# Keys projected once, diagonals built later, and a tile's scores masked and maximised in three parts

## The chip, the cores and the metric

The kernel runs on one core of one Trainium2 chip. The time is device microseconds of one execution; the median of several executions counts. The engines are named as the profile names them: PE (TensorE), PEld (its weight loads), DVE (VectorE), ACT (ScalarE), POOL (GpSimd) and SP (SyncE, which issues most DMAs).

## What is computed

A decoder layer on x of 2048 tokens by 256: a state-space block, cross-attention to 1601 context rows, and a mixture of experts, each behind a layer norm and added to x. The change touches the first two.

```python
# x + ssm(layernorm(x)):
xz = x @ W_in;  x_proj, z = split(xz)
x_conv = silu(depthwise_conv4(x_proj) + conv_b)
dt_in, B = split(x_conv @ W_x);  dt = softplus(dt_in @ W_dt + b_dt)
h = h * exp(dt * A) + dt * B * x_conv          # 2048 steps, 512 x 16 states
y = (h.sum(states) + x_conv * D) * silu(z);  out = y @ W_out
# x + attention(layernorm(x), context), one head of width 256:
q = xn @ Wq.T + bq;  k = ctx @ Wk.T + bk;  v = ctx @ Wv.T + bv
scores = q @ k.T / 16;  scores = where(mask == 0, -1e10, scores)
out = softmax(scores) @ v
```

## The kernel before

**Scan stage** (`scan_block`). The 2048 tokens are four quarters of 512 columns. The state of 512 x 16 is cut into 64 row blocks of 128, so there are 256 scan instructions of 128x512 on DVE (L612), numbered t. For each, POOL makes the input product b_in (L303, L307), ACT the decay exp(dt A) in PSUM (L503, up to NDA = 5 ahead), and PE sums the states by four matmuls per four scans (`add_states`, L817 and L820). Every 16 scans DVE multiplies by silu(z) (`gate`, L562), once PE has summed.

The first quarter's front part is written out by hand ahead of scan 0: `normal(0)` and the W_in products on PE (L653), the four-tap convolution on ACT and DVE (L451, L585), SiLU on ACT (L456), `small_product` (L688), the step sizes (L698, L592, L594, L551, L553), and DMAs that spread dt and u over partitions. POOL builds the diagonal matrices conv_d (L281) and skip_d (L286) with which PE convolves later quarters and adds x D, and pick_b (L289).

The front parts of later quarters and the preparation of attention are laid between the scans by slot numbers: quarter q's slot k stands at t = 64 (q - 1) - 22 + k. `PE_PREP` and `ACT_PREP` list the slots at which PE makes preparation n (`prepare`) and ACT copies it out of one of two PSUM banks; PE waits for the copy of n - 2. The preparations are the transposed Wv, the transposed context c_all (8), wqk = Wq' Wk (L773), fold (bias terms, L778 to L783), the values v_all (7, L808), the low parts of the context c_lo (8, L800, L801), and the first query tile. c_hi is a rounded copy of c_all.

**Attention** (`attend_and_route`), 16 tiles of 128 queries. fp32 operands are split in a high and a low part of fp32r, and a product is three matmuls (`products`, L1540). In `step(i)` PE does, in this order: transposes of p of tile i-1, groups 0 and 1 (L1557), transposes for the router's input (L1583), the scores of bank 0, transposes of p groups 2 and 3, transposes of the next normalised tile (L1631), the scores of banks 1 to 3 (bank 3 has 66 columns and is made with c_end in fp32, L1571), the product of the next query with wqk (L1638), and p times v of tile i-1 (39 matmuls). Every fourth step the router's logits follow (L1594), two steps later its ranks.

ACT copies p_hi (L1146), the query parts (L1166, L1171, L1175), and makes the exponential (L1196). DVE makes p_lo (L1270), adds the tile before to x_res (L1393), then copies the scores under the mask in two parts (L1405), multiplies xn2 with fold for the bias of the query (L1408), takes the maximum (L1411) and makes nb, the exponential's bias (L1414, L1416), then q_lo (L1419) and the moments of a coming tile. POOL fills sc with the value of masked places (L1099) and makes the deviations of coming tiles. SP loads the mask of tile i once tile i-2 is masked. `masked`, `scores_ps`, `q_ready` and `qb_ready` are the semaphores between them.

## Time and profile before

| what | us |
|---|---|
| median of 3 executions (732.65 to 734.26) | 733.09 |
| the profiled execution | 735.9 |
| its span | 734.2 |
| PE busy | 631.2 (86%) |
| DVE busy | 590.9 (80%) |
| POOL busy | 475.9 (65%) |
| ACT busy | 437.9 (60%) |

The scan stage lies between 47 and 387 us, attention between 392 and 605, routing and experts behind it. A row of a timeline gives start and duration in microseconds, engine, line, operation, names, shapes, the number of instructions, and in brackets how long the engine had been idle and what released it.

### The profile page before, as it was taken

To read this page: it belongs to the slowest core of one execution; us is meant where nothing else is said; L and a number is where in the kernel's file an instruction comes from. 1 tells how busy PE (TensorE), PEld (TensorE's weight loads), DVE (VectorE), ACT (ScalarE), POOL (GpSimd) and SP (SyncE) were. 2 spreads that over 40 slices of the span, in tenths; PEclk is the share of its full clock that TensorE was granted. 3 is DMA by queue.
4 is the path that set the end of the run, shared out by engine and by line. 5 is a ranking of instruction groups with operands and counts; after the bars stand their busy time and mean duration, and the time that the engine had idled before them with its cause. 6 is when DMAs were issued, how large, how long until landed. Compare 5 with 4: busy or idle time off the path is not lost. (4 is left out here: it accounts for less than half of the span.)

```text
span 734.2 us, 10529 instructions
## 1 busy us (share of the span) xinstructions
PE 631.2 (86%) x3166; PEld 402.5 (55%) x3166; DVE 590.9 (80%) x1040; ACT 437.9 (60%) x790; POOL 475.9 (65%) x393
## 2 busy tenths in 40 slices
PE   8769869996599964578976999999999989999993
PEld 5333213341234310045535898999998974588872
DVE  6687999999999999999896776767888778344456
ACT  3566997797897898666863454544545431344440
POOL 4169899999999999999763333332445337245652
PEclk9889988999799995598989999999999999999998
DMA  7082445535144556843315844542524024445654
GB/s 187 32 201 54 92 113 116 115 76 129 39 110 106 116 115 148 222 107 77 85 52 159 254 130 137 181 134 79 187 88 143 34 65 149 128 130 166 196 183 144
DMA packets 61621, 91.35 MB, mean 124 GB/s; under 512 B 13589, under 2 KB 46552, under 8 KB 61566
## 3 DMA queue, kind: packets, MB, share of 16 engines
q1 hardware_dynamic: 53134, 77.11, 39.7%
q0 software_dynamic: 3936, 8.72, 3.3%
q10 hardware_dynamic: 4496, 4.85, 2.0%
q8 instruction: 27, 0.44, 0.3%
q14 instruction: 28, 0.23, 0.1%
HBM read 36.54 MB, written 22.62 MB: 81 GB/s over the span
## 5 line engine op out<-in xcount | busy, mean ns | idle before, releaser
L612 DVE TENSOR_TENSOR_SCAN h<-ps,hlast,b_in 128x512 f32<-128x512 f32 x256 | 306.0, 1260 | 9.3 <-ACT ps L503 6.3
L307 POOL TENSOR_TENSOR b_in<-rep,b_rep 128x1024 f32<-128x1024 f32 x126 | 293.8, 2365 | 12.7 <-DVE h L612 12.3
L503 ACT ACTIVATE ps<-rep,neg_a 128x512 f32<-128x512 f32 x256 | 171.4, 684 | 37.7 <-DVE h L612 37.5
L820 PE MATMUL ps<-h,pick 128*32 128x512 f32 x512 | 78.8, 698 | 31.5 <-DVE h L612 31.3
L1135 POOL DMA_INDIRECT rows_by_token<-yt,yrow x46 | 45.0, 978 | 46.3 <-ACT yt L1247 22.8
L653 PE MATMUL ps<-xnT,w_in 128*128 128x512 f32 x128 | 62.1, 634 | 8.8 <-ACT xnT L360 5.5
L1270 DVE TENSOR_TENSOR p_lo<-ps,p_hi 128x512 fp32r<-128x512 f32 x64 | 35.1, 591 | 36.1 <-ACT p_hi L1146 36.0
L1540 PE MATMUL ps<-v_hi,p_hi 128*128 128x256 f32 x208 | 60.1, 289 | 1.2 <-DVE x_res L1393 1.2
L1540 PE MATMUL ps<-v_lo,p_hi 128*128 128x256 f32 x208 | 58.6, 282 | 0.0
L1540 PE MATMUL ps<-v_hi,p_lo 128*128 128x256 f32 x208 | 58.3, 280 | 0.0
L820 PEld LDWEIGHTS ps<-h,pick 128*32 128x32 f32 x512 | 11.1, 115 | 79.5 <-DVE h L612 69.1
L1146 ACT ACTIVATE p_hi<-ps 128x512 fp32r<-128x512 f32 x64 | 30.0, 516 | 37.5 <-PE ps L1557 37.5
L653 PEld LDWEIGHTS ps<-xnT,w_in 128*128 128x128 f32 x128 | 24.9, 203 | 46.3 <-issue 33.5
L1749 PE MATMUL ps<-w_exp,xT 128*128 x184 | 43.7, 380 | 0.0
L668 PE MATMUL ps<-xp,conv_d 128*128 128x512 f32 x96 | 43.6, 599 | 0.0
L1116 POOL TENSOR_TENSOR attn_rstd<-attn_mv,eps 128x1 f32<-128x1 f32 x14 | 4.1, 292 | 58.8 <-DVE attn_mv L1263 58.8
L1540 PE MATMUL ps<-c_hi,q_hi 128*128 128x512 f32 x96 | 40.9, 426 | 0.8 <-PEq L126 0.8
L1108 POOL TENSOR_TENSOR rstd3s<-mv3s,eps 128x1 f32<-128x1 f32 x16 | 3.6, 223 | 57.7 <-DVE mv3s L1399 57.7
L1540 PEld LDWEIGHTS ps<-v_hi,p_hi 128*128 128x128 f32 x208 | 39.1, 188 | 1.4 <-DVE x_res L1393 1.4
L1092 POOL DMA_INDIRECT rows_by_block<-xn,pos x32 | 32.3, 1010 | 11.2 <-issue 10.5
L1171 ACT ACTIVATE q<-ps,fold 128x128 f32<-128x128 f32 x30 | 9.4, 364 | 50.2 <-PE ps L1638 50.2
L1540 PEld LDWEIGHTS ps<-v_hi,p_lo 128*128 128x128 f32 x208 | 39.3, 189 | 0.0
(268 smaller groups left out, 1361.4 us busy)
## 6 DMA issues: line engine op xcount, KB each, us to landing
rep<-dt_u SPq DMA_DIRECT2D x248, 128.0 KB, 2.4
mask_sb<-in_mask_BxSxS_ik_dram SPq DMA_DIRECT2D x16, 800.5 KB, 4.7
xt<-rows_by_block SPq DMA_DIRECT2D x23, 258.0 KB, 2.8
rows_by_block<-pad SPq DMA_DIRECT2D x4, 1032.0 KB, 9.4
rows_by_token<-pad ACTq DMA_DIRECT2D x4, 1024.0 KB, 6.3
yb<-rows_by_token SPq DMA_DIRECT2D x6, 512.0 KB, 4.8
w_exp<-L_ffn_expert_gate_w_dram SPq DMA_DIRECT2D x15, 128.0 KB, 4.4
w_exp<-n_L_ffn_expert_up_w_dram SPq DMA_DIRECT2D x15, 128.0 KB, 4.2
```

The lines of the kernel that those rows point to most:

```text
L307: pool.tensor_tensor(b_in[:, (t - 1) % NB:(t - 1) % NB + 2, :], u_rep[:, n % 2, j - 1:j + 1, :], b_rep[q % 2][:, g, :].unsqueeze(1).to_bro ...
L503: act.activation(psA[:, t % NDA, :], dt_rep[:, n % 2, j, :], ACT.Exp, scale=neg_a[:, k:k + 1]).then_inc(exp_ready, 1)
L612: dve.tensor_tensor_scan(h[:, QC * (s % NH) + j, :], psA[:, t % NDA, :], b_in[:, t % NB, :], hlast[:, k:k + 1], ALU.mult, ALU.add).then_in ...
L653: last = pe.matmul(out, w_in[:, n, part * DI + m * P:part * DI + (m + 1) * P], xnT[:, n, :], start=(n == 0), stop=(n == KE - 1))
L668: last = pe.matmul(psF[:, m % 2, :], conv_d[:, m, n, :], xp[:, m, n:n + CH], start=(n == 0), stop=(n == NTAP - 1))
L820: last = pe.matmul(psY[32 * j:32 * j + 32, :], pick[:, :], h[:, QC * (s % NH) + j, :], start=False, stop=(g == NG - 1))
L1092: pool.indirect_dma_start(xs_dram[:, :], bass.IndirectOffsetOnAxis(ap=pos[:, t, k:k + 1], axis=0), xn3[:, t, :], None, bounds_check=NTILE ...
L1135: pool.indirect_dma_start(y_dram[:, :], bass.IndirectOffsetOnAxis(ap=yrow[:, 2 * s + a:2 * s + a + 1], axis=0), yt[:, s % YT, a, :], None, ...
L1146: act.activation(p_hi[:, a:b, :], psP[g % 2][:, 0:(b - a) * P], ACT.Copy).then_inc(pthi_ready, 1)
L1270: dve.tensor_tensor(p_lo[:, a:b, :], psP[g % 2][:, 0:(b - a) * P], p_hi[:, a:b, :].bitcast(F32), ALU.subtract).then_inc(ptlo_ready, 1)
L1540: mm = pe.matmul(out, stat[a], mov[b], start=first and n == 0, stop=last and n == 2)
L1749: last = pe.matmul(psG[i % 2][:, a * 2 * FI:(a + 1) * 2 * FI], xT[:, i % 2, cols], w_all[:, ds(e, 1), wcols].rearrange("p a n -> p (a n)") ...
```

## The change

In the scan stage: conv_d and skip_d are built once the first convolution is done, pick_b before; x's small product stands one slot later; fold, c_end and the separate c_hi copies go. Wq's rows lose their mean and gain bq / 256 (`centre_query`), and the normalised tile becomes xhat + 1, so that the bias of q comes out of the product itself. The keys are projected once: wqk times the context, with q times bk as an extra column 1601, in four banks of 402 columns, each in a high and a low part. There are 34 preparations instead of 28, in other slots.

In attention: the transposed xn2 is itself the query, so the per-tile product with wqk and its copies go. Scores are 24 matmuls of 402 columns. They are masked in three parts (banks 0 and 1, bank 2, bank 3), the maximum is taken in two (three banks, then the last), and sc's column 1601 takes the place of qb. SP, PE and ACT wait on the new counts of `masked` and `scores_ps`; where PE waited for q_ready it waits for qlo_ready.

```diff
-PE_PROJ, PE_Z, PE_XS, ... = (27, 28, 30, 33), (36, 37, 39, 40), 40, ...
+PE_PROJ, PE_Z, PE_XS, ... = (27, 28, 30, 33), (36, 37, 39, 40), 41, ...
-PREPS = 28
-PE_PREP = (34, 35, 36, 38, 39, 40, 44, 45, 46, 48, 49, 50, 52, 53, 54, 55, 56, 57, 59, 60, 62, 63, 64, 65, 66, 67, 68, 70)
-ACT_PREP = (41, 42, 43, 44, 45, 46, 47, 48, 49, 53, 54, 55, 57, 58, 59, 61, 62, 65, 67, 68, 69, 70, 71, 72, 73, 74, 75, 77)
-POOL_NEXT, ACT_NEXT, ACT_HIGH = 40, 51, (55, 57, 60, 63)
+PREPS = 34
+PE_PREP = (36, 37, 38, 39, 40, 42, 43, 44, 45, 46, 48, 49, 50, 51, 52, 54, 55, 56, 57, 58, 60, 61, 62, 63, 66, 68, 69, 70, 71, 72, 73, 74, 75, 76)
+ACT_PREP = (42, 43, 44, 45, 46, 47, 48, 49, 50, 51, 54, 55, 56, 57, 58, 60, 61, 62, 63, 64, 66, 67, 68, 69, 70, 72, 73, 74, 75, 76, 78, 79, 80, 81)
+POOL_NEXT, ACT_NEXT, ACT_CENTRE = 40, 51, 40
+SW = 4 * 402
+QB = SK
+SB = SW // NGRP
...
             inverse_deviation(0)
+            pool.wait_ge(pick_ready, 1)
+            pool.tensor_copy(pick_b[:, :, :], ...).then_inc(pick_ready, 1)
             inverse_deviation(1)
-            pool.wait_ge(xn_ready, 2)
+            pool.wait_ge(conv_done, KM)
             pool.wait_ge(s_conv, 16 * 2)
             pool.tensor_tensor(conv_d[:, :, :, :]...
             pool.tensor_tensor(skip_d[:, :, :], ...
-            pool.wait_ge(pick_ready, 1)
-            pool.tensor_copy(pick_b[:, :, :], ...).then_inc(pick_ready, 1)
...
+                        pool.tensor_scalar(next_shift[:, 0:2], next_shift[:, 0:2], -1.0, 1.0, ALU.mult, ALU.add).then_inc(next_shifted, 1)
...
+            def centre_query():
+                act.wait_ge(w_here, 48)
+                act.wait_ge(b_here, 48)
+                for a in range(KE):
+                    last = act.activation(w_raw[:, 0, a, :], w_raw[:, 0, a, :], ACT.Identity, accum_out=w_sum[:, a:a + 1])
+                last.then_inc(w_summed, 1)
+                act.wait_ge(w_summed, 1)
+                for a in range(KE):
+                    last = act.activation(w_sum[:, a:a + 1], w_sum[:, a:a + 1], ACT.Identity, bias=bq[:, a:a + 1], scale=-1.0)
+                last.then_inc(w_summed, 1)
+                act.wait_ge(w_summed, 2)
+                act.activation(w_sum[:, :], w_sum[:, :], ACT.Copy, scale=1.0 / DM).then_inc(w_summed, 1)
+                act.wait_ge(w_summed, 3)
+                for a in range(KE):
+                    last = act.activation(w_raw[:, 0, a, :], w_raw[:, 0, a, :], ACT.Identity, bias=w_sum[:, a:a + 1])
+                last.then_inc(w_centred, 1)
...
+                elif n >= K_FIRST:
+                    s, m, low = key_part(n)
+                    cols = slice(s * SB, (s + 1) * SB)
+                    if low:
+                        pe.wait_ge(minus_ready, 1)
+                        last = pe.matmul(out[:, 0:SB], minus[:, :], c_hi[:, m, cols], start=False, stop=True, skip_group_check=True)
+                    else:
                         for k in range(KE):
-                            last = pe.matmul(out[:, m * P:(m + 1) * P], wqk[:, k, m * P:(m + 1) * P], xqT[:, k, :],
-                                             start=(k == 0), stop=(k == KE - 1))
-                elif n >= LO_FIRST:
...
-                    pe.matmul(out[:, 0:b - a], ident[:, :], c_all[:, k, a:b], start=True, stop=False)
-                    last = pe.matmul(out[:, 0:b - a], minus[:, :], c_hi[:, k, a:b], start=False, stop=True)
+                            last = pe.matmul(out[:, 0:SB], wqk[:, k, m * P:(m + 1) * P], c_all[:, k, cols], start=(k == 0), stop=False,
+                                             skip_group_check=True)
...
-    SPLIT = [(0, 2 * BANK), (2 * BANK, SK)]
+    PARTS = ((0, 2), (2, 3), (3, 4))
...
             pool.memset(powers[:, :], -0.5).then_inc(rstd2, 1)
+            pool.memset(mask_sb[:, :, SK:], 1).then_inc(mask_padded, 1)
...
+                    pool.wait_ge(rstd2, 4 * (i + 1) + 4)
+                    pool.tensor_scalar(shift2[:, i + 3:i + 4], shift2[:, i + 3:i + 4], 1.0, None, ALU.add).then_inc(rstd2, 1)
...
                     act.wait_ge(xq_ps, i + 1)
-                    act.activation(xqT[:, :, :], psA[:, 0:KE * P]..., ACT.Copy).then_inc(xq_ready, 1)
-                    act.wait_ge(q_ps, i + 1)
                     if i >= 1:
-                        act.wait_ge(scores_ps, 2 * i)
-                    for m in range(KE):
-                        last = act.activation(q[:, (i + 1) % 2, m, :], psA[:, (KE + m) * P:(KE + m + 1) * P], ACT.Identity,
-                                              bias=fold[:, DM + 1 + m:DM + 2 + m])
-                    last.then_inc(q_ready, 1)
-                    act.wait_ge(q_ready, i + 1)
-                    act.activation(q_hi[:, (i + 1) % 2, :, :], q[:, (i + 1) % 2, :, :], ACT.Copy).then_inc(qhi_ready, 1)
+                        act.wait_ge(scores_ps, 3 * i)
+                    act.activation(q_hi[:, (i + 1) % 2, :, :], psA[:, 0:KE * P]..., ACT.Copy).then_inc(qhi_ready, 1)
...
-                    for s, (a, b) in enumerate(SPLIT):
-                        dve.wait_ge(scores_ps, 2 * i + s + 1)
-                        dve.copy_predicated(sc[:, a:b], mask_sb[:, par, a:b], psS[:, a:b]).then_inc(masked, 1)
-                    if i >= 1:
-                        dve.wait_ge(xn2_ready, i)
-                    dve.scalar_tensor_tensor(prod[:, :], xn2[:, par, :], 1.0, fold[:, 0:DM + 1], ALU.mult, ALU.mult,
-                                             accum_out=qb[:, :]).then_inc(qb_ready, 1)
-                    dve.wait_ge(masked, 2 * i + 2)
-                    dve.reduce_max(mx[:, par:par + 1], sc[:, :], AXX).then_inc(dve_link, 1)
...
-                    dve.tensor_tensor(full[:, :], mx[:, par:par + 1], qb[:, :], ALU.add).then_inc(qb_ready, 1)
+                    for n, (a, b) in enumerate(PARTS):
+                        dve.wait_ge(scores_ps, 3 * i + n + 1)
+                        dve.copy_predicated(banks_of(sc, a, b), banks_of(mask_sb[:, par, :], a, b), psB[:, a:b, 0:SB]).then_inc(masked, 1)
+                        if n == 1:
+                            dve.wait_ge(masked, 3 * i + 2)
+                            dve.reduce_max(mx[:, par, 0:1], sc[:, 0:3 * SB], AXX).then_inc(part_max, 1)
+                    dve.wait_ge(masked, 3 * i + 3)
+                    dve.reduce_max(mx[:, par, 1:2], sc[:, 3 * SB:SK], AXX).then_inc(part_max, 1)
+                    dve.wait_ge(part_max, 2 * i + 2)
+                    dve.scalar_tensor_tensor(full[:, :], mx[:, par, 0:1], mx[:, par, 1:2], sc[:, QB:QB + 1], ALU.max, ALU.add).then_inc(full_ready, 1)
...
-                        if s % 2 == 0 and i >= 1:
-                            pe.wait_ge(masked, 2 * (i - 1) + s // 2 + 1)
+                        if s != 1 and i >= 1:
+                            pe.wait_ge(masked, 3 * (i - 1) + (0, 0, 1, 2)[s] + 1)
...
-                    pe.wait_ge(xq_ready, i + 1)
-                    for m in range(KE):
-                        for k in range(KE):
-                            last = pe.matmul(psA[:, (KE + m) * P:(KE + m + 1) * P], wqk[:, k, m * P:(m + 1) * P], xqT[:, k, :], ...
```

## Rows read from the trace of the kernel before

**Rows 1.** The page's costliest groups: the scans.

```profile
L612 DVE TENSOR_TENSOR_SCAN h<-ps,hlast,b_in 128x512 f32<-128x512 f32 x256 | 306.0, 1260 | 9.3 <-ACT ps L503 6.3
```

**Rows 2.** Timeline of one tile of attention, 440 to 453 us, single engines.

```profile
440.54 0.86 PEld L1557 LDWEIGHTS ps<-ident,pr 128*128 128x128 f32 x8 [0.21 <-ACT pr L1196]
...
446.43 2.00 DVE L1405 COPY_PREDICATED sc<-mask_sb,ps 128x1024 f32<-128x1024 int32 x2
...
450.77 0.21 DVE L1416 TENSOR_SCALAR nb<-qb,full 128x1 f32<-128x1 f32 x1
...
452.80 0.86 PEld L1557 LDWEIGHTS ps<-ident,pr 128*128 128x128 f32 x8 [0.21 <-ACT pr L1196]
```

**Rows 3.** Timeline of PE, transposes that open steps 7, 13, 15 and 16.

```profile
478.85 1.19 PE L1557 MATMUL ps<-ident,pr 128*128 128x128 f32 x8
...
556.59 0.63 PE L1557 MATMUL ps<-ident,pr 128*128 128x128 f32 x4 [1.34 <-DVE base L1324]
...
582.09 1.19 PE L1557 MATMUL ps<-ident,pr 128*128 128x128 f32 x8
...
594.45 1.09 PE L1557 MATMUL ps<-ident,pr 128*128 128x128 f32 x8 [1.15 <-ACT pr L1196]
```

**Rows 4.** Line 585, the convolution's taps: ns min/median/max, first and last start.

```profile
L585 DVE SCALAR_TENSOR_TENSOR xc<-xp,conv_w,xc x12: 739/752/3676, 14.9 to 27.0; 128x512 f32<-128x512 f32 x12
```

**Rows 5.** Timeline of POOL at the start.

```profile
14.44 3.61 POOL L281 TENSOR_TENSOR conv_d<-ident,conv_w 128x2048 f32<-128x2048 f32 x1 [1.49 <-DVE xn L540]
```

**Rows 6.** Timelines of ACT and PE at the start.

```profile
27.79 0.63 ACT L456 ACTIVATE xc<-xc 128x512 f32<-128x512 f32 x1 [0.64 <-DVE xc L585]
...
11.38 13.97 PE L653 MATMUL ps<-xnT,w_in 128*128 128x512 f32 x32 [1.20 <-ACT xnT L443]
28.57 1.94 PE L688 MATMUL ps<-xc,w_x 128*32 128x512 f32 x8 [3.22 <-ACT xc L456]
31.21 5.53 PE L698 MATMUL ps<-xs,w_dt 128*128 128x512 f32 x8 [0.71 <-ACT xs L477]
```

**Rows 7.** Busy time by stretch: PE, PEld, DVE, ACT, POOL, granted clock, DMA share, GB/s.

```profile
29.00:30.00 1.00, 1.00 (x8) 0.00 (x0) 0.00 (x0) 0.00 (x0) 0.00 (x0) 0.50 0.00 0
```

**Rows 8.** Timeline of DVE at the start: the second minimum.

```profile
35.81 0.69 DVE L594 SCALAR_TENSOR_TENSOR dt_u<-dt_u 128x512 f32<-128x512 f32 x1
```

**Rows 9.** Timeline of PE late in the scan stage: wqk and the last products.

```profile
338.08 3.62 PE L773 MATMUL ps<-w_qkv_raw 128*128 128x256 f32 x8
...
379.47 4.63 PE L681 MATMUL ps<-w_out,zs 128*128 128x256 f32 x12
```

**Rows 10.** Timeline of DVE late in the scan stage: where it stood still.

```profile
348.31 1.28 DVE L612 TENSOR_TENSOR_SCAN h<-ps,hlast,b_in 128x512 f32<-128x512 f32 x1 [0.67 <-ACT ps L503]
351.51 0.69 DVE L562 TENSOR_TENSOR zs<-ps,zs 128x512 f32<-128x512 f32 x1 [1.92 <-PE ps L820]
...
388.95 0.69 DVE L562 TENSOR_TENSOR zs<-ps,zs 128x512 f32<-128x512 f32 x1 [1.68 <-PE ps L820]
```

**Rows 11.** Timeline of POOL at the start of attention.

```profile
395.01 1.44 POOL L1099 MEMSET sc<- 128x1601 f32 x1
```

**Rows 12.** The chain that ended last, scores of banks 1 to 3 and query product.

```profile
444.01 2.77 PE ps L1540 x12
446.79 0.39 PE ps L1571 x4
447.18 0.94 PE ps L1638 x8
```

**Rows 13.** DVE's groups by form, 404 to 590 us: busy us, mean ns.

```profile
L1411 DVE TENSOR_REDUCE mx<-sc 128x1 f32<-128x1601 f32 x14 | 25.4, 1814 | 0.0
L1405 DVE COPY_PREDICATED sc<-mask_sb,ps 128x1024 f32<-128x1024 int32 x15 | 19.6, 1305 | 0.0
L1405 DVE COPY_PREDICATED sc<-mask_sb,ps 128x577 f32<-128x577 int32 x15 | 12.0, 798 | 0.4 <-PE ps L1571 0.4
...
L1354 DVE TENSOR_REDUCE e_new<-done 128x46 f32<-128x690 f32 x1 | 0.9, 872 | 0.0
```

186 lines of the change are left out of this document (76 added, 110 removed).

## Prediction

> **What bounds the kernel now.** I read three views in this order: the table of busy time by stretch, to see which engine is full where; then the timelines, engine by engine, of the places the diff touches; then the chain that ended last, for what PE does in one tile of attention.
>
> The scan stage (47 to 387 us) belongs to VectorE. Its 256 scans fill 306 us of 340 [rows 1], and everything ahead of the first scan delays all of them. So three things count there: what comes before scan 0, where VectorE stands still, and what follows the last scan.
>
> The attention stage looks like TensorE's by its busy time, but that isn't all. In one regular tile (from 440.54 to 452.80, 12.26 us) the first weight load of the next transposes waits for ACT's exponential at both ends [rows 2]. So a ring closes in the same 12.26 us: exponential, transposes of p and bank 0's scores on PE, p_hi on ACT, p_lo on VectorE, then masks, product, maximum and nb on VectorE in one unbroken run, then the exponential again. PE's own work is only about 0.2 us shorter. The last tile is the control that the old kernel holds by itself: its step has no product for a next query and no transposes of a next xn2, and yet it takes 594.45 - 582.09 = 12.36 us, with PE idle for 1.15 us before its end [rows 3]. Work taken from PE alone buys nothing in such a step.
>
> **Part 1, the start: conv_d and skip_d built after the first convolution.** The twelve tap instructions of VectorE run from 14.91 to 27.76 though their median is 0.752 us; the longest, 3.676 us, is the one that meets GpSimd's conv_d (14.44, 3.61 us), and skip_d follows it [rows 4, 5]. Without them 12 x 0.752 = 9.0, and with the small gaps between them some 9.25: the convolution ends at 24.16 instead of 27.76. The third and fourth SiLU of xc on ACT then hang on ACT's own queue: after the table load, s0, s1, z0, s2, z1, z2, s3 in 0.55 to 0.63 us each, so s3 ends at about 25.15, where it started at 27.79 before [rows 6]. PE's W_in products end at 25.35 [rows 6], so small_product starts there, not at 28.57: 3.2 us. The clock adds to it. PE had no work for those 3.2 us, and from 29 to 30 it was granted 0.50, 1.2 GHz [rows 7]; small_product took 1.94 us and the four step-size products 5.53 [rows 6]. Without the gap I take both at 2.4 GHz: 0.97 us, and 3.5 us. The second step-size product then ends at about 28.8 instead of 35.0, and VectorE becomes the next one late: two adds and two minima of 0.75 and 0.69 us, the second minimum at 35.81 before [rows 8]. GpSimd now builds conv_d from 24.2 to 27.8 and skip_d until 29.3, and the first minimum (two operands in SBUF, as the taps have) may have to wait for its end. Sum: 35.81 becomes about 30.8, **5.0 us** earlier, and all behind it with it. Bounds: 3.2 (the clock stays low) and 5.5 (nothing waits for skip_d). The Trainium skill, page "SBUF — State Buffer", section "Who interferes with whom", says that a VectorE instruction with two SBUF inputs is shut out for the whole of a GpSimd instruction that reads SBUF, and one with at most one such input outside its two-port modes is not. By that rule the add, which reads PSUM, runs under skip_d and only the minimum waits, which is the 5.0; if the add were shut out as well, 4.3. pick_b, moved ahead, needs about 1.06 us while GpSimd waits for VectorE's moments anyway: nothing.
>
> **Part 2, the tail of the scan stage: keys projected once.** Removed: fold, four c_hi copies and c_end on ACT (about 4 us), the eight identity differences, the first tile's query product. Added: centre_query on ACT (two accumulating and two plain passes over 128x256 and three tiny ones: about 2.6 us with its waits) and eight key products of 402 columns. The product of wqk, eight fp32 records of 256 columns, takes 3.62 us at half clock [rows 9], 0.226 a record at full clock; a key part is four records of 402, 4 x 0.355 = 1.42 us, eight of them 11.4. Against some 8 us removed, PE gets about 3 us more. ACT runs up to five tiles ahead of VectorE (NDA is 5, some 6 us), so centre_query's 2.6 us doesn't reach it: nothing, and 2.6 us if that lead is gone. SP's load order isn't changed; the weights were issued at 290, some 30 us before this slot.
> What decides is the pile-up before gate 13. Before, VectorE stood still for 0.67 us for ACT and 1.92 us for PE's add_states [rows 10], because wqk, fold and the value products followed each other, the first of them at half clock. After: add_states(216) and wqk end 2.9 us behind their slot, its copy 0.6, two value slots 3.6, add_states 1.06, three more 5.4, add_states 1.06: 14.7 us after slot 46's time, and the gate wants it at 13.0. It waits 1.7 us, ACT's lag is at most 3.5 and stays inside its lead. That is **0.9 us** less than before. Bounds: 2.6 less and 3 more (wqk at half clock again, 1.8, and the slots are some 6 us too early for the value products).
> At the end, last_project took 4.63 us for twelve records at half clock [rows 9], so the last add_states came 0.9 us late (gate 15 waited 1.68 [rows 10]). Now the last preparation is six slots later and PE isn't idle ahead of last_project; at full clock twelve records of 0.226 take 2.7. **0.9 us** less; bounds 0 and 0.9.
>
> **Part 3, the start of attention.** VectorE's first mask waits for the fill of sc, which GpSimd starts at 395.01 [rows 11] behind its shift. GpSimd gets one more memset of a few columns and one more link in that chain, as long as the shift before it: **0.4 us later**. Bounds 0.2 and 0.6.
>
> **Part 4, a regular tile.** On PE: the query product goes, 0.94. Scores: 18 matmuls of 512 columns at 2.77 / 12 = 0.231 plus 0.39 for c_end, 4.55, become 24 of 402; at 402/512 of 0.231 with the fixed part kept that is 0.184 each, 4.42. PE's step shrinks by **1.08 us** [rows 12]. The ring shrinks by other things. Bank 0's six matmuls, which stand ahead of the transposes that p_hi waits for, take 1.10 instead of 1.39: -0.29, and p_lo of group 0 is through just in time. VectorE's run from the first mask (446.43) to nb (450.77 + 0.21) is 4.55 [rows 2]. New: masks cost 1305 for 1024 columns and 798 for 577 [rows 13], 1.13 ns a column and 0.14 fixed, 0.11 of it overlapped; a maximum costs 0.872 for 690 columns and 1.81 for 1601 [rows 13], 1.03 ns and 0.155 fixed. Mask 804 (1.06), mask 402 (0.49), maximum 1206 (1.41), mask 402 (0.51), maximum 395 (0.56), the two tiny ones (0.4) and the bubbles (0.2): 4.62. The product with fold (0.34 of the run) is gone, and the two more fixed parts and waits give it back. The split hides nothing here, since VectorE comes to its first mask when bank 1 is done long ago. So the ring shrinks by 0.29 - 0.07 = **0.22 us**, bounds 0.4 and -0.1. Masked waits, freed banks and GpSimd's one more op (it has 3 us of slack to the mask) cost nothing; q_lo ends 1.5 us before PE asks.
> Nine tiles of this kind give 9 x 0.22 = **2.0**. In three tiles the router's logits (1.69 us) make PE the bound: the one that ends at 478.85 took 13.80, and nobody is named as releaser of its end [rows 3]. There PE's 1.08 counts in full: **3.2**. Two tiles wait for VectorE's rank bookkeeping, 1.34 us in the one at 556.59 [rows 3]; that is VectorE's own run and stays, so 0.2 there, while the other's wait hung on PE's ranks and goes: 0.7; together **0.9**. Tile 1 runs at low clock at first and VectorE waited there for PE; bank 0 saves 0.58 and VectorE's wait goes: **1.2**. Sum of attention: 7.3 less, 6.9 with its start. Nothing behind it is touched; it moves forward as a block.
>
> **The sum**, on the profiled execution (span 734.2, 735.9 us in all, 2.8 above the median of the runs): 5.0 + 0.9 + 0.9 - 0.4 + 7.3 = 13.7. 735.9 becomes 722.2, and the median 733.09 becomes **719.4**.
>
> **Rivals.** (a) PE is the true bound: VectorE's run gets shorter than I think, because the maxima overlap the last bank's mask. Then 13 tiles give 1.08 each, some 8 us more: 711. Against it speaks the last tile [rows 3]. (b) Half the start, and a longer jam: the clock stays low through the step-size products (3.2 instead of 5.0) and gate 13 waits 4.7 instead of 1.7: 4.9 less, 724.5 or, with the split at its dear end (0.3 more in twelve tiles), 728. For it: every prepared slot is dearer on PE than the one it replaces. (c) Slower than before: PE is granted 1.2 GHz while it makes value and key products. It was at 1.2 GHz when wqk was made [rows 9], after a wait for scans. The 33 us of PE work between slots 48 and 76 then take 66 against 35 us of scans: 30 us later, about 749. It decides once more than 14 us of that work are done at 1.2 GHz. Against it: the new slots leave no such wait. The skill's page "TensorE: Matmul & The Clock Gate", section "A second HAM failure mode: psum-queue depth-cycling", describes a kernel whose short idle times between groups of matmuls let the clock swing. The attention loop now gets such idle time, 0.8 us a tile; if PE fell to 1.2 GHz there, its 11 us a tile would become 22 and the kernel some 100 us slower. The last tile had 1.15 us of it and its next transposes ran at full speed, so I give that 1 in 100. (d) The late diagonals move the wait and save nothing, because the first scan waits for DMA: 5 less, 724.4. Against it: small_product waited for ACT's SiLU, and that for the taps.
>
> **Chances.** The forecast (714 to 724) 0.62; (a) 0.10; (b) and (d) 0.20; (c) 0.05 with the clock's 0.01; no change within 0.2%, for reasons that I don't see, 0.03. The range 712.5 to 728 leaves out the far end of (a), (c) and the last. Below 731.6 is faster, above 734.6 slower, since 0.2% is about what a measurement of this kernel can tell from no change: faster 0.91, same 0.03, slower 0.06.
>
> **What would show it.** The first scan at about 41.8 instead of 46.84, the taps all near 0.75 us, PE at 1.00 between 26 and 32. A gate wait of about 1.7 near slot 56. In attention, tiles of 12.0 us with PE idle 0.8 us before the transposes and the exponential named as the releaser; 12.7 with logits. Tiles of 11.2 us would prove me wrong in part 4, a first scan later than 43.6 in part 1, and PEclk under 1.00 around slots 48 to 76 in part 2.

## The result, and the profile after

The changed kernel takes **723.95 us** (median; 723.54 to 724.58), the kernel before 733.35 beside it: ratio 0.9872, 95% interval 0.9855 to 0.9889. That is 9.4 us less, where 13.7 were forecast; it lies at the upper edge of the forecast (714 to 724) and inside the range. As a number it is nearer to the 724.4 and 724.5 of rivals (d) and (b) than to the 719.4 of the forecast, so only the traces can tell whose mechanism it was. A second set of executions on another chip gave 723.62 against 733.75, ratio 0.9863 (0.9838 to 0.9888). The profiled execution took 724.17 us.

The page of the changed kernel, its head and the scans:

```profile
span 722.1 us, 10319 instructions
...
PE 613.7 (85%) x3078; PEld 396.4 (55%) x3078; DVE 588.2 (81%) x1039; ACT 423.8 (59%) x754; POOL 479.3 (66%) x409
...
L621 DVE TENSOR_TENSOR_SCAN h<-ps,hlast,b_in 128x512 f32<-128x512 f32 x256 | 305.7, 1262 | 7.3 <-ACT ps L512 4.8
```

The scans are as before [rows 1]; what they wait for has shrunk by 2 us, and they begin earlier. The timeline of the changed kernel, single engines, in the order of the stages:

```profile
14.88 9.04 DVE L594 SCALAR_TENSOR_TENSOR xc<-xp,conv_w,xc 128x512 f32<-128x512 f32 x12 [0.56 <-ACT xc L460]
24.00 3.61 POOL L288 TENSOR_TENSOR conv_d<-ident,conv_w 128x2048 f32<-128x2048 f32 x1 [11.10 <-DVE xc L594]
25.24 1.07 PE L697 MATMUL ps<-xc,w_x 128*32 128x512 f32 x8
27.02 3.70 PE L707 MATMUL ps<-xs,w_dt 128*128 128x512 f32 x8 [0.72 <-ACT xs L486]
27.56 1.04 POOL L293 TENSOR_TENSOR skip_d<-ident,d_skip 128x512 f32<-128x512 f32 x1
28.19 0.75 DVE L601 TENSOR_SCALAR dt_u<-ps,b_dt 128x512 f32<-128x512 f32 x1 [4.27 <-PE ps L707]
28.97 0.69 DVE L603 SCALAR_TENSOR_TENSOR dt_u<-dt_u 128x512 f32<-128x512 f32 x1
...
30.36 0.69 DVE L603 SCALAR_TENSOR_TENSOR dt_u<-dt_u 128x512 f32<-128x512 f32 x1
...
41.49 1.28 DVE L621 TENSOR_TENSOR_SCAN h<-ps,hlast,b_in 128x512 f32<-128x512 f32 x1
...
345.11 0.69 DVE L571 TENSOR_TENSOR zs<-ps,zs 128x512 f32<-128x512 f32 x1 [2.76 <-PE ps L822]
...
381.67 0.69 DVE L571 TENSOR_TENSOR zs<-ps,zs 128x512 f32<-128x512 f32 x1 [0.87 <-PE ps L822]
...
395.96 1.97 PE L1555 MATMUL ps<-ident,pr 128*128 128x128 f32 x8 [5.88 <-ACT pr L1195]
...
432.86 1.09 PE L1555 MATMUL ps<-ident,pr 128*128 128x128 f32 x8 [0.84 <-ACT pr L1195]
438.47 1.57 DVE L1405 COPY_PREDICATED sc<-mask_sb,ps 128x804 f32<-128x804 int32 x2
...
442.89 0.21 DVE L1414 TENSOR_SCALAR nb<-sc,full 128x1 f32<-128x1 f32 x1
...
444.92 1.09 PE L1555 MATMUL ps<-ident,pr 128*128 128x128 f32 x8 [0.84 <-ACT pr L1195]
...
544.11 0.66 PE L1555 MATMUL ps<-ident,pr 128*128 128x128 f32 x4 [1.41 <-ACT pr L1195]
546.10 0.63 PE L1555 MATMUL ps<-ident,pr 128*128 128x128 f32 x4 [1.33 <-DVE base L1322]
```

The taps take 9.04 us instead of 12.85 [rows 4]; the second minimum starts at 30.36, not 35.81 [rows 8]; gate 13 still waits, 2.76 us instead of 0.67 and 1.92 [rows 10]; gate 15 waits 0.87 instead of 1.68. A regular tile of attention takes 12.06 us, PE idle for 0.84 before its transposes, ACT's exponential named as releaser, at both ends. Two places look worse than anything before: 5.88 us of idle PE ahead of the first transposes, which then take 1.97 us, and two waits, 1.41 and 1.33, in the tile from 544.11. The table by stretch shows PE's granted clock at those places, and ahead of gate 13 (320 to 328 us; columns: stretch, length, busy us and count of each engine, PEclk, DMA share, GB/s):

```profile
320.00:324.00 4.00, 2.74 (x17) 1.44 (x9) 4.00 (x5) 4.00 (x9) 4.00 (x3) 0.70 0.89 202
324.00:328.00 4.00, 4.00 (x15) 1.44 (x14) 4.00 (x4) 2.71 (x5) 4.00 (x3) 0.50 0.17 37
...
392.00:396.00 4.00, 0.04 (x1) 0.04 (x1) 3.86 (x9) 1.72 (x2) 0.89 (x1) 0.66 0.49 95
396.00:400.00 4.00, 4.00 (x16) 3.87 (x17) 3.37 (x5) 1.20 (x2) 3.74 (x6) 0.50 0.99 329
547.00:550.00 3.00, 3.00 (x12) 2.88 (x12) 0.69 (x1) 0.81 (x3) 2.78 (x3) 0.50 0.24 85
```

Where the 12.1 us between the two profiled spans went, with the second profiled execution of the changed kernel beside it (from the starts of the first scan, gates 12 and 15, the first and the last exponential in each timeline):

| stretch, us | before | after | after, second | forecast of the change |
|---|---|---|---|---|
| start to first scan | 46.84 | 41.49 | 41.54 | -5.0 |
| first scan to gate 12 | 282.49 | 281.37 | 282.92 | 0 |
| gate 12 to gate 15 | 59.62 | 58.81 | 57.42 | -1.8 |
| gate 15 to first exponential | 12.12 | 12.51 | 12.51 | +0.4 |
| first to last exponential | 191.60 | 187.94 | 187.40 | -7.3 |
| last exponential to end | 141.53 | 139.98 | 140.31 | 0 |

Below, interval n runs from the exponential of tile n - 1 to that of tile n. The fifth row in detail:

| interval, us | before | after | after, second | forecast |
|---|---|---|---|---|
| 1 | 13.22 | 12.79 | 13.52 | -1.2 |
| 2 to 6, 8, 10, 14 (eight) | 12.22 to 12.26 | 12.05 to 12.09 | 12.05 to 12.10 | -0.22 each |
| 7, 11, 15 (logits) | 13.88, 13.89, 13.82 | 12.83, 13.20, 12.85 | 12.87, 13.20, 12.84 | -1.08 each |
| 9 (ranks) | 12.69 | 12.08 | 12.09 | -0.7 |
| 12 | 12.31 | 12.80 | 12.80 | -0.22 |
| 13 (ranks) | 13.78 | 14.88 | 13.57 | -0.2 |

### The profile page after: what moved, and what is told of

Read it like the earlier page. It is cut to its first block and busy times, and to the rows that moved or that the text cites. A ratio compares the mean times of both kernels' runs of the same rounds, so it can differ in the third digit from the quotient of the medians.

```text
span 722.1 us, 10319 instructions
## 1 busy us (share of the span) xinstructions
PE 613.7 (85%) x3078; PEld 396.4 (55%) x3078; DVE 588.2 (81%) x1039; ACT 423.8 (59%) x754; POOL 479.3 (66%) x409
## 3 DMA queue, kind: packets, MB, share of 16 engines
q10 hardware_dynamic: 4496, 4.85, 2.0%
## 5 line engine op out<-in xcount | busy, mean ns | idle before, releaser
L822 PE MATMUL ps<-h,pick 128*32 128x512 f32 x512 | 76.3, 678 | 30.1 <-DVE h L621 30.1
L1538 PE MATMUL ps<-v_hi,p_hi 128*128 128x256 f32 x208 | 58.1, 279 | 1.2 <-DVE x_res L1391 1.2
L1195 ACT ACTIVATE pr<-sc,nb 128x1601 f32<-128x1601 f32 x16 | 26.1, 1633 | 41.5 <-DVE nb L1414 41.5
L1555 PE MATMUL ps<-ident,pr 128*128 128x128 f32 x208 | 33.1, 292 | 18.5 <-ACT pr L1195 15.9
L1538 PE MATMUL ps<-c_hi,q_hi 128*128 128x402 f32 x128 | 47.7, 373 | 0.8 <-PEq L127 0.8
L1538 PE MATMUL ps<-c_hi,q_lo 128*128 128x402 f32 x128 | 45.1, 353 | 0.0
L1538 PE MATMUL ps<-c_lo,q_hi 128*128 128x402 f32 x128 | 45.0, 352 | 0.0
L1097 POOL DMA_INDIRECT rows_by_block<-xn,pos x32 | 32.5, 1014 | 11.3 <-issue 10.7
```

The costliest lines, as they stand in the source:

```text
L822: last = pe.matmul(psY[32 * j:32 * j + 32, :], pick[:, :], h[:, QC * (s % NH) + j, :], start=False, stop=(g == NG - 1))
L1195: act.activation(pr[:, 0:SK], sc[:, 0:SK], ACT.Exp, bias=nb[:, par:par + 1], scale=SCALE, accum_out=rs[:, par:par + 1]).then_inc(exp_done, 1)
L1538: mm = pe.matmul(out, stat[a], mov[b], start=first and n == 0, stop=last and n == 2)
L1555: last = pe.transpose(psP[g % 2][:, (c - a) * P:(c - a + 1) * P], pr[:, c * P:(c + 1) * P], ident[:, :])
```

## The experiments

**The start.** Two kernels: the changed one with the early diagonals back, and the old one with the late ones alone. Both edit the same lines; shown is the first:

```diff
             inverse_deviation(0)
-            pool.wait_ge(pick_ready, 1)
-            pool.tensor_copy(pick_b...)          # back behind skip_d
             inverse_deviation(1)
-            pool.wait_ge(conv_done, KM)
+            pool.wait_ge(xn_ready, 2)
             pool.tensor_tensor(conv_d...)
```

> The changed kernel with one part undone: GpSimd builds conv_d and skip_d where it did before, as soon as xn is ready, and pick_b behind them. Theory: the whole gain at the start comes from GpSimd's builds no longer lying beside VectorE's taps. Then the twelve taps take some 12.8 us again instead of 9.04, small_product finds PE idle and at the lower clock, the first scan starts near 46.8 instead of 41.49 us, and the median is 5.3 above the changed kernel's 723.95: 729.3, within 0.5. Rival: part of the 5.35 us comes from something else at the start (another table load, other slots of the front); then the first scan starts between 42 and 45 and the time is between 725 and 728.5. A second question: the scans from the first to gate 12 took 1.1 us less in the changed kernel. If that hangs on the earlier start, the time comes out nearer 730.4; if on the moved slots, it stays at 729.3.

> The kernel before with part 1 of the change alone: pick_b first, conv_d and skip_d after the first convolution. Theory by the traces: the first scan starts at 41.5 instead of 46.84 us and all behind it moves as a block, so the profiled execution is 5.4 below that of the kernel before (735.9), 730.5. By the times of the kernel with this part undone, whose profiled execution took 729.65 us and whose three others took 726.6, the executions without the profiler gain only some 2.5: their median would be 731.3. If instead the median falls by over 4.5, the times of the kernel with the part undone were misleading, and the gain of the start is the full 5.4.

Measured: with the diagonals back, 726.69 us, ratio 0.9897 (0.9881 to 0.9912), its profiled execution 729.65, the three others 726.42 to 726.77. With part 1 alone, 728.91 us, ratio 0.9928 (0.9901 to 0.9955), profiled 730.79. Timelines, first of the kernel with the diagonals back, then of part 1 alone:

```profile
14.41 3.61 POOL L286 TENSOR_TENSOR conv_d<-ident,conv_w 128x2048 f32<-128x2048 f32 x1 [1.50 <-DVE xn L549]
15.17 12.57 DVE L594 SCALAR_TENSOR_TENSOR xc<-xp,conv_w,xc 128x512 f32<-128x512 f32 x12 [0.83 <-ACT xc L460]
28.54 1.50 PE L697 MATMUL ps<-xc,w_x 128*32 128x512 f32 x8 [2.94 <-ACT xc L465]
...
46.34 1.28 DVE L621 TENSOR_TENSOR_SCAN h<-ps,hlast,b_in 128x512 f32<-128x512 f32 x1
```

```profile
25.33 1.06 PE L688 MATMUL ps<-xc,w_x 128*32 128x512 f32 x8
...
41.50 1.28 DVE L612 TENSOR_TENSOR_SCAN h<-ps,hlast,b_in 128x512 f32<-128x512 f32 x1
```

In both traces this one part moves the first scan, by 4.85 and 5.34 us, and by the times part 1 alone is worth 4.8 to 5.3 us in the old kernel (733.75 to 728.91; the ratio gives 5.3). By the traces the start is settled. Undone in the changed kernel it cost only some 2.5 us by the ratios (0.9897 against 0.9863) where the trace says 5.5; the three executions at 726.6 have no trace, so what shortens them stays open.

**PE's clock at the start.** The old kernel, with PE kept busy where it waited for ACT:

```diff
+            for _ in range(22):
+                pe.transpose(psA[:, KM, 0:P], ident[:, :], ident[:, :])
             pe.wait_ge(s_small, 16 * 7)
             pe.wait_ge(x_evac, KM)
             small_product(0)
```

> The kernel before with 22 transposes of the identity into an unused bank put on PE between the last W_in product and small_product, some 3 us of work in the 3.2 us in which PE waits there for ACT's SiLU. Theory: the gap is what lets PE's clock fall to 0.50 at 28 us, and the low clock costs 1.94 - 0.97 us in small_product and some 2 us in the step-size products. Filled, PE stays at 1.00, the second minimum comes 2.0 to 2.5 us earlier though small_product starts no sooner, and the profiled execution takes 733.5. If the executions without the profiler don't have this drop of the clock, which would explain why they gain less at the start than the traces show, their median doesn't move (within 0.5 of the kernel before); if they have it, it falls by 2 to 2.5. Rival: the clock has other reasons than the gap, then nothing moves at all.

Measured: 731.87 us, ratio 0.9977 (0.9955 to 0.9998), but its executions fall in two heaps: three at 728.0 to 728.4, all with a mean clock of 0.947, nine at 731.0 to 733.3 with 0.936 to 0.943. The profiled one is of the first heap:

```profile
25.12 2.56 PE L835 MATMUL ps<-ident 128*128 128x128 f32 x22
28.51 1.07 PE L688 MATMUL ps<-xc,w_x 128*32 128x512 f32 x8 [0.82 <-ACT xc L456]
30.28 3.70 PE L698 MATMUL ps<-xs,w_dt 128*128 128x512 f32 x8 [0.71 <-ACT xs L477]
...
44.67 1.28 DVE L612 TENSOR_TENSOR_SCAN h<-ps,hlast,b_in 128x512 f32<-128x512 f32 x1
...
345.58 0.67 DVE L562 TENSOR_TENSOR zs<-ps,zs 128x512 f32<-128x512 f32 x1
```

small_product starts where it did (28.51) but takes 1.07 us, the four step-size products 3.70 instead of 5.53 [rows 6], and the first scan comes 2.17 us earlier: so of the 5.35 that part 1 gives, 3.2 are the taps' and 2.2 the clock's. The last row is the surprise. In this execution the old order of preparations met the full clock from 312 to 370 us, and gate 13 waited for nothing: gate 12 to gate 13 took 19.39 us, against 22.18 in the first trace of the old code and 22.21 and 22.17 in two others of it. From gate 12 to gate 15 it took 55.95 us, against 59.62: these 3.7 us are about what lies between the two heaps, but only one execution of the fast heap has a trace. The median of the slower heap, 732.25, lies 1.5 below that of the old kernel, where the trace gives the start 2.2.

**The changed kernel again, and the centring earlier.** One repeats the changed kernel; the other changes one constant, the slot at which ACT centres the query weights: `ACT_CENTRE = 31` instead of 40.

> The changed kernel as it is, a second time, on the chip of the three kernels beside it. It gives a second profiled execution and a median that they can be set against. Theory: two stretches of its first trace are particular to that execution: scans from gate 5 to gate 6 took 22.83 us there and 23.82 in the kernel before and in four others, and from gate 12 to gate 13 22.25 us where three kernels with the same code there took 20.84 to 20.89. So this trace should show 23.8 and 20.9, and nearly the same sum; the median should stand at 0.987 of the kernel before. Rival: the two belong to the code, and come again as 22.8 and 22.2.

> The changed kernel with centre_query on ACT nine slots earlier (slot 31 instead of 40 of the last front). Theory: at slot 40 its 2.6 us delay ACT's copy of wvT, PE stands still for 1.27 and 1.26 us, its clock falls to between 0.50 and 0.70 over 320 to 328 us, and the transposes of c, skip_d and add_states run at half speed, so that gate 13 waits 2.76 us for add_states. With the centring out of the way PE keeps its clock there, gate 13 waits 0.5 to 1.5 us, and the median falls by 1.3 to 2.3: 722.2. Rival: PE's slots are too dense whatever the clock (the pile-up of key and value products), gate 13 still waits over 2.3 us: 723.5 to 724.2.

Measured: 723.62 us for the repeat; 723.08 us for the earlier centring, ratio 0.9842 (0.9827 to 0.9856), by the ratios 0.2 to 0.3% below the changed kernel, by the medians 0.5 to 0.9 us, with overlapping intervals. Gate 13 in the repeat, then with the centring earlier and the clock of the stretch there:

```profile
345.31 0.69 DVE L571 TENSOR_TENSOR zs<-ps,zs 128x512 f32<-128x512 f32 x1 [1.36 <-PE ps L822]
```

```profile
344.52 0.69 DVE L571 TENSOR_TENSOR zs<-ps,zs 128x512 f32<-128x512 f32 x1 [1.01 <-PE ps L822]
```

```profile
320.00:324.00 4.00, 2.38 (x16) 0.99 (x16) 4.00 (x4) 3.58 (x7) 4.00 (x3) 1.00 0.89 203
324.00:328.00 4.00, 3.70 (x22) 1.73 (x22) 4.00 (x5) 3.43 (x7) 3.98 (x2) 1.00 0.45 100
```

The two odd stretches of the first trace did not come again in the repeat: gates 5 to 6 took 23.91 (22.83 at first), gates 12 to 13 20.85 (22.25 at first); the five traces of the new code with the centring in slot 40, other than the first, have 20.84 to 20.89. So the 2.76 us wait was that execution's, and 1.36 is usual. The short stretch from gate 5 to gate 6 is not the new code's either: the filled kernel of the old code had 22.85 there. The earlier centring keeps the clock at 1.00 from 312 to 388 us, where the repeat had 0.96 and 0.62 over 320 to 328, and brings gates 12 to 13 to 20.48 to 20.50 in all four kernels that have it: 0.36 us. My theory of that jam is right in kind, but by the traces the centring costs 0.36 and not the 1.3 to 2.3 I gave it. 1.01 us of the wait is left at full clock, and the stretch is 1.1 us longer than the 19.39 of the old order, also at full clock. So most of it is the density of PE's slots, the rival, though its own figure (over 2.3 us of waiting) missed too.

**One maximum instead of two.**

```diff
-    PARTS = ((0, 2), (2, 3), (3, 4))
+    PARTS = ((0, 2), (2, 4))
...
-                        if n == 1:
-                            dve.wait_ge(masked, 3 * i + 2)
-                            dve.reduce_max(mx[:, par, 0:1], sc[:, 0:3 * SB], AXX).then_inc(part_max, 1)
-                    dve.reduce_max(mx[:, par, 1:2], sc[:, 3 * SB:SK], AXX).then_inc(part_max, 1)
+                    dve.reduce_max(mx[:, par, 0:1], sc[:, 0:SK], AXX).then_inc(part_max, 1)
```

> The changed kernel with two masks of 804 columns and one maximum over 1601, as the kernel before had them in kind, in place of three masks and two maxima. Theory: the ring of exponential, transposes, p_hi, p_lo and VectorE's run sets a regular tile, and the split only adds a fixed part of a mask and of a maximum to that run: mask 804 twice (1.06 and 0.95 behind the first), maximum 1601 1.81, the two tiny ones 0.4 and some 0.1 of gaps are 4.3 instead of 4.63. Then a regular tile takes 11.8 instead of 12.06 us, some 12 tiles give 3.5, and the median is 720.5 (719.5 to 722). Rival: the three parts free PE's banks earlier or let the maximum begin beside the last bank's products, which PE needs; then PE waits for a mask and the time is 724 to 726. Another rival: PE is the bound of a tile; then 724.0, no change.

Measured: **720.1 us**, ratio 0.9807 (0.9794 to 0.982), its interval below that of the changed kernel (0.9855 to 0.9889). Timeline of one tile:

```profile
431.83 1.09 PE L1552 MATMUL ps<-ident,pr 128*128 128x128 f32 x8 [0.66 <-ACT pr L1195]
...
437.43 2.17 DVE L1405 COPY_PREDICATED sc<-mask_sb,ps 128x804 f32<-128x804 int32 x2
439.64 1.82 DVE L1407 TENSOR_REDUCE mx<-sc 128x1 f32<-128x1601 f32 x1
...
441.69 0.21 DVE L1411 TENSOR_SCALAR nb<-sc,full 128x1 f32<-128x1 f32 x1
```

VectorE's run from the first mask to the end of nb is 4.47 us (437.43 to 441.90) and was 4.63 (438.47 to 443.10). The tile shrinks by the same 0.16 to 0.19, to 11.88: the ring follows VectorE's run one to one, and PE's idle time falls from 0.84 to 0.66. I had asked for 0.26 (11.8); the two masks together take 2.17 and not 2.0. From the first to the last exponential it is 184.01 us, 3.4 to 3.9 less than with the split.

**Is PE the bound of a tile?** The old kernel with half of the next query's product:

```diff
                     for m in range(KE):
-                        for k in range(KE):
-                            last = pe.matmul(psA[...], wqk[:, k, ...], xqT[:, k, :], start=(k == 0), stop=(k == KE - 1))
+                        last = pe.matmul(psA[...], wqk[:, 0, ...], xqT[:, 0, :], start=True, stop=True)
```

> The kernel before with half of the next query's product on PE: per tile two records instead of four, 0.47 us less; the product is made from half of the hidden dimension only, so the scores are not the reference's. Nothing else is changed. Theory of the ring: PE's own work does not set a regular tile, so tiles of 12.26 us stay 12.2 to 12.26; the product stands behind what p_hi waits for. Only in the three tiles with the router's logits PE is the bound, and they go from 13.8 to 13.4: 1.2 to 1.4 us in all, perhaps 0.3 more where PE waits on nothing else; median 0.998 of the kernel before, 732.2. Rival: PE is the bound of the regular tiles too, with the named wait for the exponential only a record's rounding; then fourteen tiles give 0.47 each, 6.6 us, 0.991.

Measured: 733.04 us, ratio 0.9989 (0.9973 to 1.0005). The intervals say more than the time: 3 to 6 took 12.26, 12.26, 12.26 and 12.26 where they took 12.25 to 12.26; 2 fell by 0.17, 7, 11 and 15 by 0.45, 0.45 and 0.46, and 9 by 0.43. Interval 1 rose by 0.36, from 13.22 to 13.58. Timeline of a regular tile, then of the first transposes of attention:

```profile
452.70 0.85 PEld L1557 LDWEIGHTS ps<-ident,pr 128*128 128x128 f32 x8 [0.65 <-ACT pr L1196]
```

```profile
402.55 1.75 PE L1557 MATMUL ps<-ident,pr 128*128 128x128 f32 x7 [4.86 <-ACT pr L1196]
```

The idle time before the weight loads rises from 0.21 [rows 2] to 0.65: all of the work taken away became waiting. So PE's own work does not set a regular tile; together with the undivided maximum, where VectorE's run did, the ring is shown, and so is that PE bounds the tiles with logits. The last row shows the price at the start of attention: with less work ahead of it, PE waited 4.86 us for the first exponential instead of 4.41, its clock was 0.50 over 402 to 406 us (0.70 in the kernel before), and the transposes and interval 1 took longer.

**The tile of the ranks.** The first table of experts is made three steps later:

```diff
+                if i == NT - 1:
+                    route_table(0)
...
-                    if c is not None:
+                    if c is not None and (c or after == RANK_STEP + 2):
```

> The changed kernel with one step of the router's bookkeeping moved: the first table of experts (four VectorE operations) is made in step 15 of attention instead of step 12. Theory: that work made VectorE late into step 13, so PE waited 1.33 us for the base of the ranks (second wait of the tile), and PE's clock fell to 0.50 right behind; that is why the tile from 544.11 took 14.87 us and not 12.8. Then the second wait goes, the tile takes 12.1 to 13, and the median falls by 1.5 to 2.5, less at most 0.35 in step 15: 722.0. Rival: the clock drop has nothing to do with this wait, only the 0.3 or so of VectorE's work moves: 723.9.

Measured: 722.32 us, ratio 0.9834 (0.9821 to 0.9848). PE at the head of that tile:

```profile
544.70 1.09 PE L1557 MATMUL ps<-ident,pr 128*128 128x128 f32 x8 [1.45 <-ACT pr L1195]
```

Eight transposes in one row, the second wait is gone, and interval 13 takes 12.09 us. Without the edit it took 14.88, 15.17, 14.94 and 14.64 in four traces of the new code and 13.57, 13.57 and 13.28 in three. So the wait for the base costs some 1.4 us always, and another 1.3 to 1.6 where the clock falls behind it (0.50 over 547 to 550 us above). The repeat had the same two waits (1.41 and 1.34 us), kept the clock at 1.00 and took 13.57.

**The wait before the first exponential**, filled in the changed kernel:

```diff
+                if i == 0:
+                    for _ in range(38):
+                        pe.transpose(psO[:, 0:P], ident[:, :], ident[:, :])
```

> The changed kernel with 38 transposes of the identity on PE, into a bank that is not in use yet, behind the first tile's scores: some 5.2 us of work in the 5.9 us for which PE now waits for the first exponential (4.4 in the kernel before). Theory: that wait lets the clock fall to 0.50, and the first transposes of p take 1.97 us instead of 1.09, the first scores of the next tile 0.50 to 0.69 a record; that is why the first interval between two exponentials takes 13.52 us in five of the traces of the new code (12.79 and 12.24 in two) where the work is that of a tile of 12.06. Filled, it takes 12.2 or less, and the median falls by 0.6 to 1.3: 0.985 of the kernel before. Rival: the interval is bound by VectorE or ACT whatever PE's clock, and nothing moves, 0.986 to 0.987; or the transposes fall behind and delay the first real ones, then slower by up to 1.

Measured: 723.38 us, ratio 0.9849 (0.9835 to 0.9863). Timeline:

```profile
389.68 4.31 PE L1645 MATMUL ps<-ident 128*128 128x128 f32 x38
395.76 1.09 PE L1555 MATMUL ps<-ident,pr 128*128 128x128 f32 x8 [1.77 <-ACT pr L1195]
...
544.34 0.63 PE L1555 MATMUL ps<-ident,pr 128*128 128x128 f32 x4 [1.34 <-DVE base L1322]
```

The first transposes take 1.09 us instead of the 1.97 of every trace of the new code without the filling, and interval 1 takes 11.24. Without the filling it took 13.52, 13.53 and 13.52 in three traces, 12.79 and 12.25 in two, by how long the low clock lasted; so the filling is worth 1.0 to 2.3 us, where I expected 0.6 to 1.3 of the time. Interval 13 was 1.37 longer than in the repeat in this trace (14.94; clock 0.69 over 546 to 550 us), and the times hardly move.

**Several at once.** First undivided maximum, table in step 15 and centring in slot 31; then the maximum, the centring and the filling; then these three with the table in step 14.

> The changed kernel with all three edits: masks of 804 columns and one maximum, the table in step 15, the centring in slot 31. Theory: they touch different places (VectorE's run in each tile; the second wait of the tile that makes the ranks; gate 13), so their gains add, measured against the changed kernel: about 4.3 for the undivided maximum, of which 1.3 came from the same bad tile as the table's, 2.2 for the table, 0.5 to 1 for the centring: 5.5 to 6.5 below the changed kernel, 0.979 of the kernel before, about 718. Rival: the gains all come from the one disturbed tile; then it is no faster than the kernel with the undivided maximum alone, 0.981.

> Undivided maximum, centring in slot 31, and PE filled ahead of the first exponential, the table left in step 12. The kernel with all three edits before had the table in step 15; its sixteenth exponential came 1.2 us earlier than with the undivided maximum alone, yet the stretch behind took 143.7 us instead of 140.0, with the clock at 0.50 to 0.85 over 580 to 592 us. Theory: the table in step 15 left PE idle for 3.5 of 8 us there, which brought the clock down; without that edit the stretch behind takes 140.0 to 140.5 again, and the gains of the undivided maximum (3.4 by its time), the centring (0.3) and the filling (0.6 to 1.3) add to 0.979 of the kernel before, 718.5. Rival: the drop behind attention is chance and comes again: 0.982 to 0.985.

> The same with the table in step 14, where VectorE has no other bookkeeping with logits or ranks ahead of PE's waits. Theory: the tile of the ranks takes 11.9 instead of 13.3 us, step 14 costs at most 0.4 more, the stretch behind is untouched since step 15 is, and the time is 1 to 1.3 below the kernel beside it: 0.977, 717.3. Rival: step 14's state and weights are themselves late into step 15, the clock falls in the stretch behind as with the table in step 15, and it is no better than the kernel beside it or up to 3 us slower.

| edits | us | ratio | first to last exponential | behind it |
|---|---|---|---|---|
| maximum alone | 720.1 | 0.9807 (0.9794 to 0.982) | 184.01 | 140.04 |
| + table 15, centring | 722.58 | 0.9861 (0.9828 to 0.9894) | 182.78 | 143.72 |
| + centring, filling | 719.77 | 0.9811 (0.9784 to 0.9839) | 184.27 | 139.92 |
| + centring, filling, table 14 | 720.27 | 0.9807 (0.9793 to 0.982) | 183.66 | 140.32 |

The gains don't add. With the table in step 15, the last exponential came 1.2 us earlier and the rest took 3.7 longer: PE was busy for 4.55 of the 8 us from 576, and over 584 to 588 its clock was 0.50. In the kernel with the maximum alone it was busy for 5.32 and stayed at 1.00. But the idle time alone doesn't bring the drop: the kernel with the table in step 15 alone had PE busy for 4.24 of the matching 8 us, kept its clock, and its rest took 140.6 us. The rows of the two, first with the undivided maximum, then with the table alone:

```profile
584.00:588.00 4.00, 4.00 (x20) 4.00 (x20) 3.36 (x9) 0.60 (x1) 2.75 (x5) 0.50 0.00 0
```

```profile
579.67:587.67 8.00, 4.24 (x32) 3.43 (x32) 7.40 (x31) 4.00 (x8) 0.00 (x0) 1.00 0.37 98
```

So what makes the clock fall there in one kernel and not in the other stays open. With the table in step 14, interval 13 fell to 11.92 and interval 15 rose to 14.87, by this wait for VectorE's logits:

```profile
568.07 0.63 PE L1554 MATMUL ps<-ident,pr 128*128 128x128 f32 x4 [2.07 <-DVE lg L1275]
```

So the rival named there was right that step 14's work comes late into step 15 and that nothing is gained; the drop of the clock behind attention that it named did not come (1.00 from 564 to 596 us). Alone, the table in step 15 was worth 1.3 us by the medians (723.62 to 722.32); with the undivided maximum and the early centring it cost more than it gave (722.58 against 720.1). The three fastest kernels of the study, 0.5 to 0.6% under the change, all take back the divided maximum; what else they hold can't be told apart by their times.

## Why the forecast came out as it did

**The start: right.** -5.35 against -5.0. The difference is the one place where I let the minimum wait for skip_d: skip_d ran from 27.56 to 28.60, before the minimum at 28.97, as it took 1.04 us and not 1.5. The add, which reads PSUM, ran under it in its usual 0.75 us. The Trainium skill, "SBUF — State Buffer", section "Who interferes with whom", says so of an instruction with at most one SBUF input, outside the two-port modes; the trace agrees.

**Gate 15: right; gate 13: loose in the working.** Together -1.8 was forecast; it was -0.81 in the first trace of the new code and -2.20 in the second. Of this gate 15 gave 0.88 and 0.87 where I said 0.9, and as I said by the clock: 0.53 and 0.61 over 376 to 384 us before, 1.00 in both traces after. The stretch up to gate 13 was 0.07 longer in the first trace and 1.33 shorter in the second, where I said 0.9 less. The gate's wait, 1.7 in my sum, was 2.76 and 1.36. What I didn't see is that the old code's 22.18 us for this stretch is itself a matter of the clock: 19.39 without a drop, which the new order, dearer on PE slot by slot, never reached (20.48 at best).

**The start of attention: right** at 0.39, but only half of its cost. I put GpSimd's longer chain there and left PE out. Taking the query product away from PE lengthened its wait for the first exponential from 4.41 to 5.88 us (half of the product taken away gave 4.86); the clock was 0.50 when work came, and the first transposes took 1.97 us instead of the 1.31 of this row of the kernel before:

```profile
402.85 1.31 PE L1557 MATMUL ps<-ident,pr 128*128 128x128 f32 x8 [4.41 <-ACT pr L1196]
```

This made **interval 1** the first mis-sized term: -1.2 forecast, -0.43 and +0.30 measured, -1.98 with the wait filled (13.22 to 11.24). I had written that tile 1 "runs at low clock at first" and still booked bank 0's saving and VectorE's wait as if it would be no slower.

**The regular tile: right in mechanism and nearly in size**: -0.19 where I said -0.22, 12.06 us where I said 12.04, idle time 0.84 where I said 0.8, VectorE's run 4.63 where I said 4.62. PE lost 1.08 us of work a tile and the tile 0.19. Logits tiles gave 1.05 and 0.97, but the one at 11 only 0.69: ahead of the second four transposes of p, PE waited 0.26 us until VectorE had read the logits, behind its bookkeeping (at 520.70 in the second trace). PE is no longer the only bound there.

**Interval 12: the cover that failed.** I wrote that GpSimd's one more operation costs nothing, with 3 us of slack to the mask. It does so in regular tiles; in this one it cost most of 0.7 us (+0.49 where -0.22 was forecast). The second trace of the changed kernel, VectorE and GpSimd:

```profile
535.27 2.18 DVE L1296 COPY xn<-at_f 128x4 f32<-128x4 f32 x1
...
535.92 1.46 POOL L1104 MEMSET sc<- 128x1608 f32 x1
```

and the same two in the kernel before:

```profile
545.23 1.79 DVE L1298 COPY xn<-at_f 128x4 f32<-128x4 f32 x1
...
545.51 1.45 POOL L1099 MEMSET sc<- 128x1601 f32 x1
```

A copy of four columns, which takes 0.16 to 0.17 us in its three other places, ends when the memset ends, in both. It starts while the second of two indirect DMAs still runs on GpSimd ahead of the memset, so which of the two holds it can't be told. GpSimd's queue, from the first of these DMAs on, begins 0.36 us later against the exponential than before (3.03 instead of 2.67), so the copy is held 0.39 us longer, and VectorE with it. I didn't test this by moving the memset; it is read from rows.

**Interval 13: the largest miss of the first trace**, 1.3 of the 3.7 us that attention fell short, and none in the second, where it took 0.21 less than before and I had said 0.2. The wait for the ranks' base stayed, as I said. What I left out is that PE now waits 1.41 us for the exponential and, four transposes later, 1.33 for the base, where in three traces of the old code the second wait stood alone (1.34 or 1.35, the interval 13.8), and that its clock can fall there. I had the rule for it and gave it 1 in 100 as a matter of every tile. The Trainium skill, "TensorE: Matmul & The Clock Gate", section "A second HAM failure mode: psum-queue depth-cycling", tells of a clock that swings with short idle times; the 0.84 us in each regular tile did not bring that on, where the table by stretch shows 1.00 (404 to 412 and 538 to 542 us), but behind two longer ones close together, in one tile out of sixteen, it fell in four traces of seven.

In sum attention gave 3.66 instead of 7.32 in the first trace (4.20 in the second). The shortfall: interval 1 0.77, the eight regular ones 0.26, logits 0.53, interval 9 0.09, interval 12 0.71, interval 13 1.30.

**The base of the sum, and luck in it.** Against the profiled execution of before, 735.9, the forecast was 722.2, and the profiled execution of after took 724.17: only 2.0 more. That nearness is in part luck. The terms that I had forecast gave 9.4 us in the first trace (5.35 + 0.81 - 0.39 + 3.66), 4.3 less than the 13.7; two stretches for which I had said nothing gave 2.7 more. One is 1.1 between the first scan and gate 12, which did not come again; the other is 1.6 behind attention (1.2 in the second trace). In the second trace the terms gave 11.3. Part of the gain behind attention was the old trace's own: that stretch took 141.53 us in it, and 140.89, 140.91 and 141.71 in three other traces of the same code. I then took the 13.7, worked out on an execution 2.5 above the median, from the median 733.09. Executions of the old kernel in this study lie between 729.1 (mean clock 0.945) and 735.5 (0.934), all below that one. The median fell by 9.4, short of 13.7 by 4.3. The terms alone fell short by 4.3 in the first trace, which leaves nothing of the miss to the base, and by 2.4 in the second, which leaves it some 2 us; which of the two is usual can't be told from two traces.

**The rivals.** The measured time is within 0.6 us of what (b) and (d) gave, but neither mechanism was there. PE as the bound of a tile, (a), is out, by the half product. (b) is out in its first half, as small_product and the step-size products ran at full clock (1.07 and 3.70 us) and the first scan came 5.35 earlier; its longer jam, 4.7 us at gate 13, was 2.76 at worst. Nothing waited for DMA at the first scan, (d). The slow case (c) did not come: PE stayed at full clock over the value and key products (1.00 from 332 to 388 us in both traces), though it fell to 0.50 just ahead of them, over 324 to 328 us, in the first.

## What to carry to other kernels

When a change takes work off an engine that wasn't the bound, ask where its idle time becomes long, not only whether it is idle: here 1.08 us a tile off PE gave 0.19 back, and at two places the longer waits cost 1 to 2 us of low clock, at the second in some executions only. Before dividing an operation to overlap it, look whether the engine that runs it comes late or early to its input: VectorE came late, so the division was a plain cost of 0.17 us a tile. And sum against one trace only what that trace has in common with the median: take a second trace of the kernel before, and compare stretch by stretch.

## What was not expected of the hardware

- PE's clock fell where no busy table would make one look: after 5.88 us of idle it was 0.50 and the next eight transposes took 1.97 us, after 4.86 us seven took 1.75, after 4.41 us eight took 1.31, after 1.77 us, with 4.31 us of filling ahead, 1.09.
- With the same code in the tile and nearly the same waits the clock falls or does not fall: interval 13 took 13.3 to 13.6 us in three traces and 14.6 to 15.2 in four. Mean clock and time go together from one execution to the next: in the kernel with the filled gap 0.947 with 728.0 to 728.4 us, 0.936 to 0.943 with 731.0 to 733.3.
- A copy of 128x4 on VectorE, 0.16 to 0.17 us elsewhere, took 1.79 and 2.18 us beside the end of an indirect DMA and a memset of 1601 and 1608 columns on GpSimd, and ended with the memset.
